# A decoder layer over 32 sequences on one core: other orders and banks in the repeating step, written-out first and last steps, and one bias folded into another in set-up

### What does this kernel compute?

```python
# block 1: 16 heads of 32, cosine scores, the top quarter of each row
q, k, v = heads(x @ Wq + bq), heads(x @ Wk + bk), heads(x @ Wv + bv)
scores = einsum('bhqd,bhkd->bhqk', q / norm(q), k / norm(k))
scores = scores / (sigmoid(x.mean(axis=1) @ Wt + bt) + 0.5)
vals, idx = top_k(scores, S // 4)
attn = scatter(softmax(vals), idx)              # zero elsewhere
out = merge_heads(attn @ v) @ Wo + bo
gate = sigmoid(x @ Wg + bg)
x = layernorm(x + gate * out + (1 - gate) * x)
# block 2: cross attention to the context, one head
a = softmax((x @ Wq2 + bq2) @ (ctx @ Wk2 + bk2).T)
x = layernorm(x + a @ (ctx @ Wv2 + bv2))
# block 3: a weighted sum of 8 of 32 adapters
x = layernorm(x + x @ sum_k(w[k] * W[ids[k]]).T + sum_k(w[k] * b[ids[k]]))
```

### What was edited?

Four things are changed in it, and no operation of the repeating step is altered other than the value projection.

- The step's list is written anew for each engine, with another starting point: the masking of the last set, the second half of the output projection and `mixing` (gate, residual, statistics of block 1) of sequence i - 1 now stand inside step i; `choose_sides(i + 1, 0)` ends it; `keep_top`, the query and key reductions and the statistics stand at other places among the searches.
- The banks of nearly all operations and with them the waits between TensorE's operations are others.
- The flags are gone: an `opening()` is written out up to step 2, and a `closing()` for the last step and what follows it. The eight sums of adapter weights on VectorE, before on either side of the first moments, all stand ahead of them.
- The bias of the values is no longer added by a matmul behind each value projection. In set-up it is multiplied by Wo (`adapter_bias`: four matmuls more) and added to the output bias, since the kept weights of a row sum to one.

The value projection and the set-up:

```diff
             def adapter_bias(n):
                 pe.wait_ge(s_late, 16 * (NLATE + NW))
-                pe.wait_ge(s_fw, 1)
+                pe.wait_ge(s_fw, 1 + KD)
+                pe.wait_ge(s_wo, 16)
                 g, a = BF
+                for kt in range(KD):
+                    pe.matmul(W[FILL_BANK[n]][0:GROUP, :], bv_wide[:, kt], w_o[:, kt],
+                              start=kt == 0, stop=kt == KD - 1)
...
             def project(dst, src, w, bias, t, kts=KD, first=False):
                 for kt in range(kts):
-                    pe.matmul(dst, src[:, kt, t * P:t * P + P], w[:, kt], start=kt == 0, stop=False)
+                    last = bias is None and kt == kts - 1
+                    mm = pe.matmul(dst, src[:, kt, t * P:t * P + P], w[:, kt], start=kt == 0, stop=last)
+                if bias is None:
+                    return mm
...
-                project(W[BANK_V[t]][:], xT, w_v, BV, t, first=isinstance(b, int) and b == 0).then_inc(s_v_f, 1)
+                project(W[BANK_V[t]][:], xT, w_v, None, t).then_inc(s_v_f, 1)
...
             def split_late_biases():
                 dve.wait_ge(s_empty, BIASED)
+                dve.wait_ge(s_more, 1)
+                dve.tensor_tensor(bias_f32[0:GROUP, 1], bias_f32[0:GROUP, 1], bias_more, ALU.add).then_inc(s_added, 1)
+                dve.wait_ge(s_added, 1)
                 split_biases(1)
```

VectorE's new repeating step whole, and the ends of it in `closing()`:

```diff
+            def body(i, p):
+                step.restart()
+                turn_to_guess(i, 0, 0)
+                turn_to_guess(i, 0, 1)
+                search(i, 0, 0)
+                search(i, 0, 1)
+                set_threshold(i, 0)
+                query_sums(i + 1, 0)
+                choose_sides(i, 1)
+                turn_to_guess(i, 1, 0)
+                query_sums(i + 1, 1)
+                keep_top(i, 0)
+                mixing(i - 1, 1 - p)
+                search(i, 1, 0)
+                key_sums(i + 1, 0)
+                temperature(i + 1)
+                turn_to_guess(i, 1, 1)
+                search(i, 1, 1)
+                set_threshold(i, 1)
+                choose_sides(i, 2)
+                cross_max(i - 1)
+                key_sums(i + 1, 1)
+                turn_to_guess(i, 2, 0)
+                cross_scale(i - 1)
+                turn_to_guess(i, 2, 1)
+                keep_top(i, 1)
+                search(i, 2, 0)
+                search(i, 2, 1)
+                cross_statistics(i - 1, 1 - p)
+                query_moments(i + 1, 0)
+                set_threshold(i, 2)
+                choose_sides(i, 3)
+                turn_to_guess(i, 3, 0)
+                turn_to_guess(i, 3, 1)
+                keep_top(i, 2)
+                search(i, 3, 0)
+                query_moments(i + 1, 1)
+                moments(i + 1)
+                search(i, 3, 1)
+                set_threshold(i, 3)
+                ffn_statistics(i - 1, 1 - p)
+                keep_top(i, 3)
+                choose_sides(i + 1, 0)
...
+                ffn_statistics(B - 2, 0)
+                mixing(B - 1, 1)
+                cross_max(B - 1)
+                cross_scale(B - 1)
+                cross_statistics(B - 1, 1)
+                ffn_statistics(B - 1, 1)
```

The banks of the step:

```diff
-        BANK_Q = (0, 0)
-        BANK_K = (2, 1)
-        BANK_G = (3, 2)
+        BANK_Q = (2, 0)
+        BANK_K = (0, 2)
+        BANK_G = (2, 2)
...
-        BANK_CN = (2, 1, 3, 1)
-        BANK_AT = (0, 3, 3, 2)
-        BANK_TP = ((2, 0, 2, 1), (0, 3, 3, 0), (0, 3, 2, 2), (2, 0, 3, 2))
+        BANK_CN = (1, 1, 3, 0)
+        BANK_AT = (1, 3, 3, 3)
+        BANK_TP = ((3, 1, 2, 1), (1, 3, 2, 0), (2, 1, 0, 3), (0, 3, 0, 1))
```

More of the change, by code:

```diff
@@ L564, in norm3, with opening @@
                 layernorm(b, p, s_y3s, x3, s_x3, LN_EPS, store_wait)
[L566 to L569, removed]
+            def opening():
                 step.restart()
[L571 to L611, removed]
@@ L613, in _ @@
-            setup()
[L614 to L621, removed]
-            step.restart()
[L623 to L628, removed]
+                norms(0, 0)
@@ L630, in _ @@
+            setup()
+            opening()
+            for k in range(2, B - 1):
+                body(k, k % 2)
+                step.restart()
+            step.restart()
+            closing()
         @block.scalar
@@ L1113, in _, with opening @@
-            body(B - 2, 0, "steady")
-            body(B - 1, 1, "last")
-            body(B, 0, "drain")
+            def opening():
+                take_x(0, 0)
+                take_x(0, 1)
+                negate_bias()
+                take_query(0, 0)
+                take_query(0, 1)
+                take_key(0, 0)
+                keep_turned(1, 0)
+                keep_turned(2, 1)
+                keep_turned(3, 2)
+                keep_turned(4, 3)
+                take_temp(0)
+                take_key(0, 1)
+                keep_turned_key(5, 0)
+                keep_turned_key(6, 1)
+                take_value(0, 0, 0)
+                keep_cross_weights(7, 0)
+                keys_to_16(0, 0)
+                keep_cross_weights(8, 1)
+                take_keys(0, 0, 0)
+                queries_to_16(0, 0)
+                take_queries(0, 0)
+                keep_cross_weights(9, 2)
+                keep_adapter_bias(10)
+                keep_cross_weights(11, 3)
+                keep_cross_bias(12)
+                keys_to_16(0, 1)
+                take_queries(0, 1)
+                queries_to_16(0, 1)
+                take_key_sums(0)
+                take_key_moments(0)
+                take_value(0, 1, 0)
+                keep_adapters(13, 0)
+                keep_adapters(14, 1)
+                keep_adapters(15, 2)
+                take_gate(0, 0, 0)
+                keep_adapters(16, 3)
+                kept_fill()
+                take_row_means(0)
+                take_keys(0, 1, 0)
+                exps(0, 0, 0)
+                exps(0, 0, 1)
+                copy_scores(0, 0, 0)
+                take_gate(0, 1, 0)
+                signs(0, 0, 0)
+                copy_scores(0, 0, 1)
+                signs(0, 0, 1)
+                exps(0, 1, 0)
+                copy_scores(0, 1, 0)
+                take_x(1, 0)
+                exps(0, 1, 1)
+                copy_scores(0, 1, 1)
+                take_x(1, 1)
+                take_query(1, 0)
+                signs(0, 1, 0)
+                signs(0, 1, 1)
+                take_query(1, 1)
+                take_unsure(0, 0)
+                take_key(1, 0)
+                take_temp(1)
+                copy_scores(0, 2, 0)
+                copy_scores(0, 2, 1)
+                signs(0, 2, 0)
+                take_probs(0, 0, 0, 0)
+                take_key(1, 1)
+                exps(0, 2, 0)
+                take_probs(0, 0, 0, 1)
+                take_probs(0, 0, 1, 0)
+                exps(0, 2, 1)
+                signs(0, 2, 1)
+                take_probs(0, 0, 1, 1)
+                take_value(1, 0, 1)
+                take_unsure(0, 1)
+                keys_to_16(1, 0)
+                take_keys(1, 0, 1)
+                take_attended(0, 0)
+                take_queries(1, 0)
+                queries_to_16(1, 0)
+                keys_to_16(1, 1)
+                copy_scores(0, 3, 0)
+                take_queries(1, 1)
+                queries_to_16(1, 1)
+                signs(0, 3, 0)
+                copy_scores(0, 3, 1)
+                take_key_sums(1)
+                take_key_moments(1)
+                take_value(1, 1, 1)
+                signs(0, 3, 1)
+                take_gate(1, 0, 1)
+                take_unsure(0, 2)
+                take_probs(0, 1, 0, 0)
+                take_row_means(1)
+                take_keys(1, 1, 1)
+                exps(0, 3, 0)
+                take_probs(0, 1, 0, 1)
+                take_probs(0, 1, 1, 0)
+                exps(0, 3, 1)
+                take_probs(0, 1, 1, 1)
+                take_probs(0, 2, 0, 0)
+                take_attended(0, 1)
+                take_probs(0, 2, 0, 1)
+                take_probs(0, 2, 1, 0)
+                exps(1, 0, 0)
+                copy_scores(1, 0, 0)
+                take_gate(1, 1, 1)
+                signs(1, 0, 0)
+                copy_scores(1, 0, 1)
+                take_unsure(0, 3)
+                exps(1, 0, 1)
+                take_probs(0, 2, 1, 1)
+                signs(1, 0, 1)
+                take_ctx(0)
+                take_out(0, 0, 0)
+                copy_scores(1, 1, 0)
+                take_attended(0, 2)
+                copy_scores(1, 1, 1)
+                take_probs(0, 3, 0, 0)
+                exps(1, 1, 0)
+                take_x(2, 0)
+                take_probs(0, 3, 0, 1)
+                take_probs(0, 3, 1, 0)
+                signs(1, 1, 0)
+                take_x(2, 1)
+                take_probs(0, 3, 1, 1)
+                exps(1, 1, 1)
+                signs(1, 1, 1)
+                take_query(2, 0)
+                take_attended(0, 3)
+                take_query(2, 1)
```

(202 more changed lines are left out.)

1495 lines of the change are left out of this document (820 added, 675 removed).

### What did one profiled run look like?

The page is one execution under the profiler, slowest core; times in us unless marked ns, Lnnn a source line. Parts: engine busy times, 40 slices in busy tenths (PEclk is TensorE's granted clock), DMA queues, the critical chain, the costliest instruction groups (busy, mean ns, idle before and its releaser), DMA issues. The chain is left out here.

```text
span 3158.5 us, 58635 instructions
## 1 busy us (share of the span) xinstructions
PE 2744.3 (87%) x15992; PEld 1589.0 (50%) x16154; DVE 2731.7 (86%) x10121; ACT 2112.8 (67%) x5970; POOL 1577.7 (50%) x2284
## 2 busy tenths in 40 slices
PE   6799999989899789998998999999998998889745
PEld 4455555545455445554554555555554554545433
DVE  4889989888898899988988898999988898889881
ACT  3577777766677557776776777777767776667641
POOL 3355555545455344554544555555545455545422
PEclk8899999999999889998999999999999999999977
DMA  6000000000000000000000000000000000000000
GB/s 229 8 18 25 25 22 25 19 11 25 25 25 22 5 24 25 25 22 5 25 25 25 25 21 25 13 17 25 25 25 22 25 19 12 25 25 15 11 11 14
DMA packets 43674, 80.04 MB, mean 25 GB/s; under 512 B 3914, under 2 KB 12106, under 8 KB 43186
## 3 DMA queue, kind: packets, MB, share of 16 engines
q1 hardware_dynamic: 41682, 69.18, 6.7%
q0 software_dynamic: 1504, 5.77, 0.5%
HBM read 58.16 MB, written 16.78 MB: 24 GB/s over the span
## 5 line engine op out<-in xcount | busy, mean ns | idle before, releaser
L523 POOL TENSOR_SCALAR probs<-probs,kept_inv 128x256 f32<-128x256 f32 x1024 | 473.0, 481 | 585.4 <-DVE kept_inv L1910 585.4
L789 ACT ACTIVATE scores<-score_ps,neg_guess 128x256 f32<-128x256 f32 x1024 | 395.9, 476 | 226.2 <-DVE kept_inv L1910 191.3
L1872 DVE SCALAR_TENSOR_TENSOR probs<-scores,threshold,probs 128x256 f32<-128x256 f32 x1011 | 433.2, 492 | 121.7 <-ACT unsure_n L815 63.8
L824 ACT ACTIVATE probsT<-work_ps 128x512 f32<-128x512 f32 x512 | 292.9, 598 | 182.5 <-PE work_ps L1122 180.7
L809 ACT ACTIVATE near<-scores 128x256 f32<-128x256 f32 x1024 | 410.9, 411 | 4.3 <-DVE nearest L1839 1.2
L1835 DVE MATCH_REPLACE8 near<-nearest,near 128x256 f32<-128x256 f32 x1024 | 407.2, 408 | 0.0
L1122 PE MATMUL work_ps<-ident,probs 128*128 128x128 f32 x2072 | 320.2, 289 | 87.5 <-POOL probs L523 38.6
L1831 DVE MAX8 nearest<-near 128x8 f32<-128x256 f32 x1024 | 358.4, 412 | 9.8 <-DVE near L1823 8.5
L1839 DVE MAX8 nearest<-near 128x8 f32<-128x256 f32 x1024 | 357.2, 411 | 0.0
L490 POOL TENSOR_TENSOR inv_norm<-sumsq,minus_half 128x32 f32<-128x32 f32 x64 | 351.0, 5485 | 5.3
L1122 PEld LDWEIGHTS work_ps<-ident,probs 128*128 128x128 f32 x2072 | 237.0, 146 | 174.9 <-issue 77.4
(11 more groups left out here) (174 smaller groups left out, 5269.5 us busy)
## 6 DMA issues: line engine op xcount, KB each, us to landing
x_in<-in_x_dram SPq DMA_DIRECT2D x32, 512.0 KB, 3.7
x_res<-in_x_dram SPq DMA_DIRECT2D x32, 512.0 KB, 3.7
out_dram<-rows SPq DMA_DIRECT2D x32, 512.0 KB, 3.0
c_sb<-in_ctx_dram SPq DMA_DIRECT2D x32, 256.0 KB, 2.6
rows<-in_L_ffn_W_dram SPq DMA_DIRECT2D x8, 512.0 KB, 5.4
gate_t<-in_L_ffn_W_dram SPq DMA_DIRECT2D x3, 512.0 KB, 3.9
v_sb<-in_L_ffn_W_dram SPq DMA_DIRECT2D x3, 512.0 KB, 4.7
w_q<-in_L_attn_Wq_dram POOLq DMA_DIRECT2D x1, 1024.0 KB, 8.7
```

Of the source, the lines that this page charges most:

```text
L523: pool.tensor_scalar(probs[:, s % 2, h, j], probs[:, s % 2, h, j], kept_inv[:, s % 2, n:n + 1], 1.0, ALU.mult, ALU.mult).then_inc(s_pr, 1)
L789: last = act.activation(scores[:, s % 2, h, j], score_ps[:, j, h], ACT.Identity, bias=neg_guess[:, t, n:n + 1])
L824: act.activation(probsT[:, h, 2 * a:2 * a + 2], W[BANK_TP[s][2 * h + a]][:].rearrange("p (h k n) -> p h k n", h=2, k=NT), ACT.Copy).then_i ...
L1872: step.mark(dve.scalar_tensor_tensor(out=probs[:, r, h, j], in0=scores[:, r, h, j], scalar=threshold[:, r, k:k + 1], in1=probs[:, r, h, j] ...
```

### How long did it take before?

| | |
|---|---|
| time, median of 3 | 3161.23 us (3159.7 to 3163.51) |
| the profiled execution, time / span | 3160.47 us / 3158.5 us |
| mean granted TensorE clock | 0.959 |
| busy over the span: PE, DVE, ACT, POOL | 2744.3, 2731.7, 2112.8, 1577.7 us (87%, 86%, 67%, 50%) |
| first and last of the 32 stores of results | at 266.2 and 3155.4 us |
| HBM traffic over the span | 24 GB/s |

### Faster or slower?

Run time went up by 2.1%.

The changed kernel takes 3228.46 us (median; 3223.46 to 3230.1) and the kernel before 3160.88 us beside it: a ratio of 1.021, 95% interval 1.0192 to 1.0228. It is some 67 us slower. The profiled execution has a span of 3227.5 us, and its granted TensorE clock is 0.936, where it was 0.959. One sequence leaves every 94.7 us between the first and the last store (at 287.7 and 3224.3 us), where it was 93.2.

What follows compares the result with a forecast made beforehand. VectorE and TensorE, nearly equally loaded, were taken to bound the steps, with VectorE's work a floor. From 3161 us, 45 for the steady steps and 5 for both ends were subtracted: 3111 us, range 3050 to 3175.

Steps and rivals of the forecast that it cites:

- 83.5 us a step is a floor: Repeating steps: VectorE and TensorE each work about 83.5 of 93.2 us, idle 9.7; the floor lies 270 us below today.
- The steady steps give back 45 us: Repeating steps: shorter waits, fewer small gaps and the dropped bias matmuls save 1.5 us each, about 45 us in all.
- 57.6 + 15.8 us of waits: Repeating steps: waits for the count of unsure rows (57.6) and cross scores (15.8), which a new order can take first.
- small gaps: Unlisted short idle times of VectorE and TensorE, perhaps adding as much again as the two waits.
- The waits "by issue" stay: At the masking and the loop's head, 41.1 + 38.9 us belong to branches and loop, so no order removes them.
- The value bias is worth a third of TensorE's 24 us: Two matmuls of 0.379 us leave each step, 24 us over the run; only a third counts, where VectorE waits on TensorE.
- The two ends gain 5 us together: Opening and last sequence: turning the context and projecting the first half early may save some 5 us; 5 taken for both.
- the adapter sums: Opening: all adapter sums now precede the first search, which may cost what the tighter order gains there.
- The strongest way to end slower: VectorE's searches: late mixing, query reductions or moments lose 1 to 2 us net a step, about 3195 us; slower 0.19.

### Why was the prediction wrong?

The change was forecast to save 50 us (3111 us) and cost some 67 (3228.46 us, ratio 1.021).

**The main cause of the outcome is on VectorE, which sets the pace.** Two things carry most of it. First, the new order puts VectorE's instructions beside GpSimd's, and there they take longer: over the 29 repeating steps the same 9115 instructions took 2513.48 us instead of 2442.38, 71.1 more, against 53.3 us of idle time that the order saved, so these steps came out 17.8 us longer. The largest single piece, the small `choose_sides` of the third set (its first instruction, on 8 elements a row), met GpSimd's normalisation in 30 of 32 sequences and took 1.53 us on average instead of 0.17; with it placed behind two reductions that GpSimd does not slow, the kernel took 3188.5 us, 43 less. Second, the written-out second step took 117.1 us instead of 89.3; with the lists of the repeating step in its place on VectorE, ScalarE and GpSimd (TensorE's stayed the same), the kernel took 3196.7 us, 31.5 less. With both, it took 3160.25 us, the time of the kernel before. The rest, 15.6 us ahead of the first search, 1.4 in the first step and 6.4 at the end, was not tried by itself.

Point by point:

- *"No order shortens VectorE's work, so 83.5 us a step is a floor."* This is the step that failed. An order cannot take instructions away, but it changes how long they are, in both directions: an XOR is 345 ns alone and 550 to 559 beside GpSimd's scaling of the probabilities. The first instruction of `set_threshold` averaged 445 ns in the kernel before and 290 in the new order, which is a gain of the same kind. The forecast read busy time as a constant and never asked what GpSimd runs beside the new places. With GpSimd's scaling and additions cut short to 8 columns in both kernels, the distance of 67 us shrank to 20 (3102.81 and 3122.99 us), and in the repeating steps the changed order came out 25.9 us ahead.
- *The steady steps give back 45 us.* The forecast's own terms do not add up to that: 57.6 + 15.8 us of waits, about as much again in small gaps and 8 for the bias are some 155 us, and why 45 of them were taken is not said. As a size for the idle time alone 45 was near: 53.3 us of it went in the 29 steps, which is luck of the estimate and not its reasoning. The wait for the count of unsure rows fell from 57.6 to 12.3 us and that for the cross scores went, as foretold. This gain was given back by the longer instructions of the first point.
- *The waits "by issue" stay.* In sum they did, 80.0 us before (in 2600 us) and 84.5 after (in 2660), but not one by one: those at the masking fell from 41.1 to 27.2 us and the one at the loop's edge (the jump at the end of VectorE's loop) grew from 38.9 to 57.3, 13 times each. Before, the edge follows the statistics of block 1 (1.6 us of queued work), now the three short instructions of `choose_sides`. Why it grew was not tried; behind the same three instructions it cost 4.7 us ten times and 3.3 us three times.
- *The value bias is worth a third of TensorE's 24 us.* With the folding alone put into the kernel before, it took 3163.87 us, ratio 1.0002 (0.9992 to 1.0011), so nothing over the whole. One profiled execution has 6.6 us gained in the steps and 5.9 lost ahead of the first search, a set-up cost that the forecast put at nothing; the split is within the spread of single executions.
- *The two ends gain 5 us together.* They lost 51.2 us: 15.6 ahead of the first search, 1.4 in the first step, 27.8 in the second, 6.4 in the last. The forecast took the written-out opening for a tighter version of the old one and never followed one chain through it. It also misread the adapter sums: in the kernel before, too, all eight stood ahead of the first search, but four of them (10.1 us) filled the time between the first moments and the first signs. In the changed kernel VectorE waits 9.0 us there and 9.8 for the products that the moments are made of. That part was read from the traces and not tried by itself; the folding may account for up to 5.9 of the 15.6 us.
- *The strongest way to end slower was that TensorE or GpSimd brings what mixing, the query reductions or the moments need late.* The wrong mechanism: from 300 to 2960 us the wait for GpSimd's result ahead of mixing is 18.8 us in all, and the reductions and moments have no wait of note. In the steady steps GpSimd costs by running at the same time, not by being late.

The lower clock is a rival that no run sets apart: TensorE was granted 0.936 to 0.939 in the changed kernel and 0.959 in the profiled run of the kernel before. In the steady steps it cannot be the main cause, since VectorE's idle time fell there; at the two ends its share is open. The fully repaired kernel ran as fast as the one before at 0.943 to 0.947.

On the mechanism: the Trainium skill, SBUF — State Buffer, section "Who interferes with whom", states that VectorE and GpSimd share one pair of ports by an exclusive lock held for a whole instruction, that VectorE needs it for `tensor_scalar` in its two-port modes and for instructions with two inputs in SBUF (against a GpSimd instruction that reads SBUF), and that `tensor_reduce` never contends on this chip. The traces agree in most rows: `choose_sides` of the third set ended 25 to 30 ns after the GpSimd instruction that began ahead of it in all 30 cases, the XOR and the two-input instructions of masking and of `set_threshold` were the ones drawn out, and the two reductions put in its stead kept their length (the first 677 to 687 ns in all 32 cases of that run, 28 of them beside the normalisation). They do not agree in one: beside GpSimd's instruction that takes the norms to a power (128x32, 5.48 us) 125 XORs of the changed kernel averaged 346 ns and 228 masking instructions 479, as beside nothing, so by these records that instruction does not shut VectorE out for its whole length. No run here looks at the ports themselves.

### What carries over to other kernels?

Where two engines slow each other, busy time belongs to an order and not to an instruction: before moving work on the engine that sets the pace, list which of its instructions take longer beside the other engine (compare the mean, the median and the longest of one line), and place there those that do not. A wait row names where the engine stood when something else was late; if moving the waiting instruction only moves the wait, look at the lists of all engines together, and compare with a part of the same kernel that runs the same work well. Beginnings and ends written out by hand want the same look by stretch as the loop: here one step lost 27.8 us, more than the 17.8 of the 29 after it together.

### What did the runs show of the hardware that was not expected?

- A VectorE TENSOR_SCALAR on 128x8 took up to 1798 ns beside a GpSimd TENSOR_TENSOR on 128x1024 and 0.17 us without; an XOR on 128x256 345 ns alone and 550 to 559 beside GpSimd's scaling, but 346 to 349 beside GpSimd's power of 128x32. MAX8 and MATCH_REPLACE8 of the same size averaged 404 to 415 ns beside each of GpSimd's frequent instructions.
- GpSimd is slowed in return: its scaling of 128x256 averaged 481 ns before and 535 in the changed kernel. Nearly all of that is 60 of the 1024, which stand beside the two instructions of `mixing` on 128x512 and took 1.24 and 1.42 us on average, against 478 ns beside nothing and 502 beside an XOR.
- The edge of VectorE's loop costs idle time, and not the same everywhere: 2.93 to 3.25 us in the 13 cases of the kernel before, 3.3 us three times and 4.7 us ten times in the changed one. One of each from VectorE's timelines, before and after:

```profile
1599.96 0.69 DVE L1782 TENSOR_REDUCE sumsq<-sq 128x16 f32<-128x512 f32 x1 [3.02 <-issue]
```

```profile
1043.51 0.61 DVE L2221 TENSOR_SCALAR near<-scores,flip 128x256 int32<-128x256 int32 x2 [4.75 <-issue]
```
